# The softmax sums of three head groups merged, inverted once and spread by stream shuffles, in a two-layer vision tower

**Profiler page.** The page is one execution under the profiler, slowest core; times in us unless marked ns, Lnnn a source line. Parts: engine busy times, 40 slices in busy tenths (PEclk is TensorE's granted clock), DMA queues, the critical chain, the costliest instruction groups (busy, mean ns, idle before and its releaser), DMA issues.

```text
span 6445.3 us, 137330 instructions
## 1 busy us (share of the span) xinstructions
PE 5750.3 (89%) x48384; PEld 4425.1 (69%) x48384; DVE 3766.1 (58%) x7488; ACT 2299.5 (36%) x4416; POOL 1518.0 (24%) x1943
## 2 busy tenths in 40 slices
PE   4899998999999999999999999999999999999997
PEld 3666676776776677677766766767766777677665
DVE  1455665556556556556655665565565565566564
ACT  1233333333433333333333333333333333333332
POOL 2222222222222222222222222222222222222221
PEclk7899999999999999999999999999999999999998
DMA  3324334344244244243343342442442432433421
GB/s 59 64 55 79 57 62 74 58 65 70 57 71 68 55 75 65 54 79 62 57 76 57 65 73 56 69 69 56 72 68 54 76 65 54 79 61 58 78 53 30
DMA packets 569074, 411.64 MB, mean 64 GB/s; under 512 B 75642, under 2 KB 568354, under 8 KB 569036
## 3 DMA queue, kind: packets, MB, share of 16 engines
q1 hardware_dynamic: 559052, 407.50, 36.8%
q10 hardware_dynamic: 9984, 3.63, 0.4%
HBM read 154.30 MB, written 19.37 MB: 27 GB/s over the span
## 4 chain that ended last, share of the span: by engine, by line
PE 57%; DVE 20%; issue 13%; DMA 5%; ACT 2%; SPq 1%; POOL 1%; DVEq 0%; POOLq 0%; ACTq 0%
PE ps L431 11%; DVE mx L1085 9%; PE ps L640 8%; PE ps L612 8%; PE ps L480 6%; DMA Qs<-mT 5%; PE ps L651 4%; PE ps L572 3%; DVE inv L1105 3%; PE ps L540 2%; PE ps L541 2%; PE ps L498 2%; DVE n L1046 2%; PE ps L617 2%; DVE st L1028 1%
## 5 line engine op out<-in xcount | busy, mean ns | idle before, releaser
L1085 DVE TENSOR_REDUCE mx<-ps 98x4 f32<-98x788 f32 (+2 forms) x1536 | 1296.9, 866 | 559.5 <-PE ps L576 443.1
L1105 DVE RECIPROCAL inv<-ps 128x396 f32<-128x396 f32 x384 | 1008.6, 2627 | 531.0 <-PE ps L651 530.8
L889 ACT ACTIVATE P<-ps 99x788 f32<-99x788 f32 (+2 forms) x1536 | 1063.5, 741 | 612.0 <-PE ps L617 501.3
L612 PE MATMUL ps<-Qs,Ks 99*99 99x197 bf16 (+2 forms) x6144 | 821.3, 259 | 239.9 <-DVE mx L1085 125.8
L572 PE MATMUL ps<-Ks,Qs 96*98 96x197 bf16 (+2 forms) x6144 | 837.4, 247 | 202.9 <-DVE mx L1085 164.9
L612 PEld LDWEIGHTS ps<-Qs,Ks 99*99 99x99 bf16 (+1 forms) x6144 | 700.0, 137 | 405.6 <-issue 162.3
L572 PEld LDWEIGHTS ps<-Ks,Qs 96*99 96x99 bf16 (+1 forms) x6144 | 651.2, 129 | 369.8 <-DVE mx L1085 256.4
L431 PE MATMUL ps<-w_s,xb 96*98 96x192 f32 (+1 forms) x4096 | 766.1, 341 | 57.5 <-DMA xb<-in_x 57.5
L431 PEld LDWEIGHTS ps<-w_s,xb 96*98 96x98 f32 (+1 forms) x4096 | 724.2, 256 | 91.5 <-issue 57.5
L363 POOL TENSOR_TENSOR O<-O,inv 128x396 f32<-128x396 f32 x384 | 392.4, 1022 | 1659.1 <-DVE inv L1105 1659.1
L1078 DVE TENSOR_TENSOR rest<-ps,parts 96x396 f32<-96x396 f32 x512 | 288.7, 564 | 767.4 <-ACT parts L852 767.4
(11 more groups left out here) (98 smaller groups left out, 7340.1 us busy)
## 6 DMA issues: line engine op xcount, KB each, us to landing
Qs<-parts SPq DMA_DIRECT2D x1536, 74.2 KB, 2.7
Ks<-parts SPq DMA_DIRECT2D x1536, 74.2 KB, 2.7
xb<-in_x SPq DMA_DIRECT2D x384, 196.0 KB, 9.0
xb<-in_x SPq DMA_DIRECT2D x384, 189.0 KB, 10.2
out<-outb SPq DMA_DIRECT2D x256, 73.5 KB
Qs<-mT ACTq DMA_DIRECT2D x256, 13.9 KB
out<-outb SPq DMA_DIRECT2D x128, 0.8 KB
w_s<-in_w SPq DMA_DIRECT2D x1, 582.0 KB
```

Of the source, the lines that this page charges most:

```text
L612: mm = pe.matmul(ps[0:r, 2 * z + h // 2, c0 + lo:c0 + TOK], Ks[s][0:SR + PARTS, hd, tile_cols(2 * b + a)], Qs[s][0:SR + PARTS, hd, image_c ...
L889: nc.scalar.activation(dst, score_slot(u % 2, ROWS[a], lo, TOK - lo), ACT.Exp, scale=SCALE).then_inc(exp_done[s].sem, 1)
L1085: dve.tensor_reduce(mx[0:ROWS[a], b, a, GH * g:GH * (g + 1)].rearrange("p (k h) -> p k h", k=2), score_slot(u % 2, ROWS[a], 0, keys), AX_X ...
L1105: dve.reciprocal(inv[s][g][:, :], ps[:, 4, 0:PT]).then_inc(inverted[s].sem, 1)
```

**Timings so far.**

| what | value |
|---|---|
| time, median of 3 (lowest to highest) | 6456.24 us (6452.88 to 6470.19) |
| the profiled execution: its time, its span | 6447.06 us, 6445.3 us |
| busy: TensorE, VectorE, ScalarE, GpSimd | 89%, 58%, 36%, 24% |
| granted TensorE clock, whole span | 0.938 |
| granted TensorE clock, 3222 to 3229 us; 3229 to 3241 us | 0.65; 1.00 |
| chain that ended last: PE, DVE, issue, DMA | 57%, 20%, 13%, 5% |
| waits of TensorE for row maxima, matmuls of pass 1 and pass 2 | 164.9 us, 125.8 us |

**Task.**

```python
h = concatenate([cls_tok, tok(x)], axis=1)                 # 128 x 197 x 192
h = h + attn(layernorm(h))                                 # causal
h = h + ffn_attn(layernorm(h))                             # q, k, v with top-2 low-rank experts
# in both layers
attn = softmax(score, axis=-1)                             # 12 heads, 197 x 197
out = einsum('bhqk,bhkd->bhqd', attn, v)                   # divided by the sum of its row of exp
out = out.reshape(B, S, 192) @ wo.T
```

**Change tried.** Each group writes its sums to a row of its own: 16 + g, where V has its column of ones, and the other unused rows of the first group get ones too, so that a sum of the three outputs has usable values there. GpSimd adds the three outputs into `tot` (two additions a layer), VectorE inverts `tot` in place, and one stream shuffle for each group copies row 16 + g of every block of 32 rows to all its 32 rows. The three multiplications follow on GpSimd. The six matmuls with `sel`, and the waits that kept PSUM bank 4 free for them, are gone. The diff, cut to its core (what is left out: declarations, the loading of `sel`, and the same changes before and behind the loop):

```diff
@@ -322,7 +321,8 @@
                      (Ks[0][SR:SR + PARTS, :, :], 1.0), (Ks[1][SR:SR + PARTS, :, :], 1.0),
                      (nT2[:, :, :], 1.0), (P[:, :, :], 0.0),
-                     (V[0][:, :, :, HD:HD + 1], 1.0), (V[1][:, :, :, HD:HD + 1], 1.0)]
+                     *[(V[s][:, :, GH * g:GH * (g + 1), HD + g:HD + g + 1], 1.0) for s in range(2) for g in range(GROUPS)],
+                     *[(V[s][:, :, 0:GH, HD + GROUPS:32], 1.0) for s in range(2)]]
             assert len(fills) == N_INIT
             for k, (dst, value) in enumerate(fills):
                 pool.memset(dst, value).then_inc(init_done.sem, 1)
...
@@ -356,6 +356,18 @@
                 hold_wait(pool)
                 pool.tensor_copy((h1k, h2k)[s][:, :, :], (h1, h2)[s][:, :, :]).then_inc(kept[s].sem, 1)
+            def merge(s, n, g):
+
+                pool.wait_ge(av_copied[s].sem, av_copied[s].at(n, 4 if g == 1 else 6))
+                if g == 1:
+                    if later(n):
+                        pool.wait_ge(inverted[s].sem, inverted[s].at(n - 1, GROUPS))
+                else:
+                    pool.wait_ge(merged[s].sem, merged[s].at(n, 1))
+                hold_wait(pool)
+                pool.tensor_tensor(tot[s][:, :], O[s][:, 0, :] if g == 1 else tot[s][:, :], O[s][:, g, :],
+                                   ALU.add).then_inc(merged[s].sem, 1)
+
             def divide(s, n, g):
                 pool.wait_ge(inverted[s].sem, inverted[s].at(n, g + 1))
...
@@ -370,16 +382,18 @@
                 rsqrt(2, i, 0, n2_normed)
                 rsqrt(2, i, 1, n2_normed)
                 if done is not None:
-                    divide(1, done, 2)
+                    merge(1, done, 2)
+                    for g in range(GROUPS):
+                        divide(1, done, g)
                 if att is not None:
                     keep(0, att)
                 cut_chunks(1, i, range(4))
                 if att is not None:
-                    divide(0, att, 0)
+                    merge(0, att, 1)
                 if emb is not None:
                     rsqrt(0, emb, 0, h0_normed)
                 if att is not None:
-                    divide(0, att, 1)
+                    merge(0, att, 2)
                 if emb is not None:
                     rsqrt(0, emb, 1, h0_normed)
                     rsqrt(1, emb, 0, n1_normed)
...
@@ -387,13 +401,13 @@
                 if emb is not None:
                     rsqrt(1, emb, 1, n1_normed)
                 if att is not None:
-                    divide(0, att, 2)
+                    for g in range(GROUPS):
+                        divide(0, att, g)
                 if emb is not None:
                     cut_chunks(0, emb, range(3))
-                divide(1, i, 0)
                 if emb is not None:
                     cut_chunks(0, emb, [3])
-                divide(1, i, 1)
+                merge(1, i, 1)
             def embed(n):
                 for which, used in ((0, h0_normed), (1, n1_normed)):
...
@@ -517,8 +535,6 @@
             def turn_hw(n, reader):
                 pe.wait_ge(hw_done.sem, hw_done.at(n, 1))
-                if later(n):
-                    pe.wait_ge(inverted[1].sem, inverted[1].at(n - 1, GROUPS))
                 pe.wait_ge(reader[0].sem, reader[0].at(reader[1], reader[2]))
                 for t in range(4):
                     pe.transpose(ps[0:ER, 4, t * TR:(t + 1) * TR], hw[:, t, :], id_s[0:TR, 0:TR])
...
@@ -618,7 +634,7 @@
                                            mask_s[0:r, 2 + a, 0:r], start=False, stop=True)
                     mm.then_inc(p2_mm[s].sem, 1)
-            def av(s, n, v, before=None):
+            def av(s, n, v):
...
@@ -626,14 +642,11 @@
                 if v == 0:
                     pe.wait_ge(v_copied[s].sem, v_copied[s].at(n, 2))
                 pe.wait_ge(exp_done[s].sem, exp_done[s].at(n, 2 * v + 2))
-                if v == 1 - s:
+                if v == 1:
                     pe.wait_ge(mT_copied[s].sem, mT_copied[s].at(n, 2))
-                elif v == s:
-                    if before is not None:
-                        pe.wait_ge(inverted[before[0]].sem, inverted[before[0]].at(before[1], GROUPS))
-                else:
-                    pe.wait_ge(av_copied[s].sem, av_copied[s].at(n, v if v >= 4 - s else v - 1))
-                bank = AV_BANK[s][v]
+                elif v >= 2:
+                    pe.wait_ge(av_copied[s].sem, av_copied[s].at(n, v - 1))
+                bank = AV_BANK[v]
                 for a in range(2):
                     lo = ROWS[0] if (s == 0 and a == 1) else 0
                     for h in range(GH):
...
@@ -642,13 +655,6 @@
                                        P[:, (2 * v + a) % 4, h * TOK + lo:(h + 1) * TOK],
                                        start=(a == 0), stop=(a == 1))
                 mm.then_inc(av_mm[s].sem, 1)
-
-            def sums(s, n, g):
-
-                pe.wait_ge(av_copied[s].sem, av_copied[s].at(n, AV_OF_SUM[g]))
-                if g >= 1:
-                    pe.wait_ge(inverted[s].sem, inverted[s].at(n, g))
-                pe.matmul(ps[:, 4, 0:PT], sel_s[:, :], O[s][:, g, :], start=True, stop=True).then_inc(sum_mm[s].sem, 1)
             def embed(n, last):
...
@@ -706,7 +709,6 @@
                 e1 = (0, att) if att is not None else (1, i - 1)
                 project(0, i, 0, (last[0], last[1], 1))
-                p1(sums, 2)
                 if done is not None and att is not None:
                     v1(att, 1)
                 project(0, i, 1, (last[0], last[1], 2))
...
@@ -748,12 +750,10 @@
                 a0(pass2, 3)
                 a0(av, 2)
                 a0(pass2, 4)
-                a0(sums, 0)
                 a0(av, 3)
                 d1(patch, 0, 1, None)
                 a0(pass2, 5)
                 a0(av, 4)
-                a0(sums, 1)
                 d1(patch, 1, 0, (rest_done[1], i, 4))
                 a0(av, 5)
                 pass1(1, i, 0, e1)
...
@@ -765,7 +765,6 @@
                 pass1(1, i, 3, e1)
                 pass1(1, i, 4, e1)
                 d1(second, 0)
-                a0(sums, 2)
                 pass1(1, i, 5, e1)
                 v2(i, 1, (h0_normed, emb, 2) if emb is not None else (rest_done[1], i, 4))
                 pass1(1, i, 6, e1)
...
@@ -785,17 +784,15 @@
                 av(1, i, 0)
                 d1(qk1, 0)
                 pass2(1, i, 2)
-                av(1, i, 1, e1)
+                av(1, i, 1)
                 d1(qk1, 1)
                 pass2(1, i, 3)
                 av(1, i, 2)
                 d1(qk1, 2)
-                sums(1, i, 0)
                 pass2(1, i, 4)
                 av(1, i, 3)
                 d1(qk1, 3)
                 pass2(1, i, 5)
-                sums(1, i, 1)
                 av(1, i, 4)
                 d1(v1, 0)
                 av(1, i, 5)
...
@@ -1097,12 +1093,17 @@
                 link(dve_max[s], n, dve.tensor_copy(p[:, :, 1, :], mxr[:, :, :]))
                 dve.tensor_tensor(p[:, :, 2, :], mxr[:, :, :], p[:, :, 1, :], ALU.subtract).then_inc(max_parts[s].sem, 1)
-            def invert(s, n, g):
-
-                dve.wait_ge(sum_mm[s].sem, sum_mm[s].at(n, g + 1))
+            def invert(s, n):
+
+                dve.wait_ge(merged[s].sem, merged[s].at(n, 2))
+                hold_wait(dve)
+                dve.reciprocal(tot[s][:, :], tot[s][:, :]).then_inc(turned[s].sem, 1)
+                dve.wait_ge(turned[s].sem, turned[s].at(n, 1))
                 if later(n):
-                    dve.wait_ge(divided[s].sem, divided[s].at(n - 1, g + 1))
-                dve.reciprocal(inv[s][g][:, :], ps[:, 4, 0:PT]).then_inc(inverted[s].sem, 1)
+                    dve.wait_ge(divided[s].sem, divided[s].at(n - 1, GROUPS))
+                hold_wait(dve)
+                for g in range(GROUPS):
+                    dve.stream_shuffle(inv[s][g][:, :], tot[s][:, :], [HD + g] * 32).then_inc(inverted[s].sem, 1)
             def add(s, n, b):
                 res, dst = (h1k, h2) if s == 0 else (h2k, outb)
...
@@ -1193,7 +1194,7 @@
                 a0(maximum, 1)
                 a0(maximum, 2)
                 if done is not None:
-                    invert(1, done, 2)
+                    invert(1, done)
                 a0(maximum, 3)
                 a0(maximum, 4)
                 a0(maximum, 5)
...
@@ -1210,10 +1211,8 @@
                 a0(max_cut, 1, m0)
                 remainder(1, i, 2, r1)
                 remainder(1, i, 3, r1)
-                a0(invert, 0)
                 d1(stats_h0, emb, 0)
                 d1(norm_h0, emb, 0)
-                a0(invert, 1)
                 maximum(1, i, 0)
                 maximum(1, i, 1)
                 maximum(1, i, 2)
...
@@ -1223,6 +1222,7 @@
                 maximum(1, i, 4)
                 maximum(1, i, 5)
                 max_cut(1, i, 0, m1)
+                a0(invert)
                 d1(stats_n1, emb, 0)
                 maximum(1, i, 6)
                 d1(norm_n1, emb, 0)
...
```

(41 more changed lines are left out.)

**Estimate beforehand.** TensorE was taken to set the pace, except in two stretches where it waits for VectorE's row maxima; 4.3 + 2.4 - 3.3 = 3.4 us for each of 62 bodies, or 210 us, gave 6665 us, range 6530 to 6770.

**After the run.** The kernel now needs 7.3% more time.

The changed kernel took 6933.92 us (6930.5 to 6937.9), beside 6461.18 us for the kernel before on the same chip: a ratio of 1.0732, with a 95% interval of 1.0718 to 1.0746. It is slower by 7.3%, in the direction that was forecast, but by 473 us where 210 were forecast (6665 us), and above the range of 6530 to 6770.

A forecast was written before the change was run, and what follows sets the result against it.

The forecast's parts named there:

- TensorE would pay the inversion nearly in full: Layer-two maxima, behind the first cut: VectorE has no gap, so one reciprocal and three shuffles cost 4.3 us a body.
- the forecast's sum: Per body 4.3 + 2.4 - 3.3 = 3.4 us, for each of 62 bodies, or 210 us slower.
- Shuffles at the price of an elementwise operation: Both inversions: no row has a shuffle, so each was priced as a 396-column elementwise operation, 0.57 us.
- The layer-two output projection would come 2.4 us later: Layer-two inversion: three more shuffles, then three divisions, hold the projection from 3256.9 to about 3259.3 us.
- Removing the broadcast matmuls was worth about 0.67 us each: Six broadcasts go; five stand where TensorE is the limit, gaining 5 x 0.67 = 3.3 us; the sixth gives nothing.
- the term for the layer-two maxima stretch: Layer-one inversion behind the first cut of maxima: 2.6 + 3 x 0.57 = 4.3 us, nearly all paid by TensorE.
- GpSimd's four additions: On GpSimd: four additions of about 1 us are hidden, as it is 24% busy.
- The granted clock: TensorE: longer gaps may leave it more often at its lower clock; shorter shuffles would work the other way; no size.
- The stretch of the layer-two tail: Layer-two tail: projection 2.4 us later, less one broadcast, 1.7 us a body.
- The strongest way to the other side: Maxima slack absorbs most inversion (1.5 us lost, not 6.7); broadcasts' 3.3 us win: about 6345 us; over 0.3% faster 0.13.

**Why the prediction was right in direction and wrong in size.**

The main cause of the slowdown is the place of the layer-one inversion: VectorE now inverts in the middle of the layer-two maxima, where TensorE waits for VectorE. With that inversion alone moved behind the last maximum of the stretch, the changed kernel took 6334 us, 1.7% less than the kernel before, where the change as made took 7.3% more.

The forecast was right about these points:

- **TensorE would pay the inversion nearly in full.** It was priced at 4.3 us a body. The kernel before with 4.72 us of useless reciprocals in that place took 409 us more, and TensorE's waits for maxima rose by 279 us, 4.4 us in each of 64 bodies. (The loop runs 61 bodies, not 62, and three more stand outside it; the forecast's sum hardly changes by that.)
- **Shuffles at the price of an elementwise operation.** 0.57 us was assumed; the trace has 0.595 us for one and 0.50 us from start to start, and 0.26 us between the reciprocal and the first. With the inversion moved late, shuffles took 0.59 to 0.75 us. The inversion held VectorE for 4.4 to 4.7 us. The Trainium skill, "VectorE: DVE Perf Modes", section "Rules for kernel authors", puts a shuffle of 2048 elements a partition at about 2400 ns; by columns that would be an estimate of 0.46 us for 396, and the trace agrees roughly with its 0.50.
- **The layer-two output projection would come 2.4 us later.** It came 6.7 us behind the start of the layer-two reciprocal against 4.1, which is 2.6 us, just behind GpSimd's third multiplication.
- **Removing the broadcast matmuls was worth about 0.67 us each.** The stretches with four of them got 3.6 us shorter, where 4 x 0.67 = 2.7 us was forecast. About 0.9 us of the 3.6 is idle time of TensorE, which went with its waits for the transfer of maxima into Q (79 us in the kernel before, 18 now). No run took out the broadcasts alone.

The step that failed is the term for the layer-two maxima stretch, "4.3 us, nearly all paid": it measured 8.2 us (29.45 against 21.23). Two things were missing from it, and the second one reaches into the layer-two tail as well.

- **A collision of GpSimd with VectorE.** The forecast held GpSimd's four additions to be hidden, as GpSimd is only 24% busy, and did not ask what runs beside GpSimd's work. The three layer-one multiplications now come in a row, at the moment when VectorE normalizes n1 from SBUF to SBUF in float32. These two operations took 3.31 us in place of 0.67 and ended 0.41 us behind the third multiplication. With only the multiplications moved ahead of the power before them, they took 0.67 us, the stretch 26.80 us, and the kernel 4.4% more than before, not 7.3%. The Trainium skill, "SBUF — State Buffer", section "SBUF: two separate sides", states that VectorE in a two-port mode and GpSimd contend for a shared pair of ports which one of them holds for a whole instruction while the other blocks; the trace agrees with the blocking, since a VectorE operation of 0.38 us took 3.02 here and ended 0.1 us behind GpSimd's. It goes further, since VectorE stayed blocked over three GpSimd instructions in a row. That is not the rule: with the multiplications moved ahead, a waiting VectorE operation got in behind the first of them, after 1.07 us, and what decides between the two was not tested. The same collision happens in layer two (1.35 us against 0.67), with one of GpSimd's additions; with that addition put first, 36 us came back.
- **The granted clock.** The forecast named it and gave it no number. TensorE spent 27.3 us of a body at the lower level (1.2 GHz) against 10.4 before. Removing 384 broadcasts at 0.67 us should have taken 257 us from its busy time; it rose by 65 us, so the same work ran 322 us longer. The kernel with the useless reciprocals shows what one new gap of about 5 us in each body does: 102 us more busy time with identical matmuls. Moving the multiplications out of the collision gave back another 48 us. The largest part of the 322 us lies elsewhere, in the layer-two tail: TensorE's busy time there is 20.4 us a body against 17.5, for fewer matmuls, some 180 us in all.

The terms close the account of the two profiles: waits for maxima +433 us, waits for normalized tiles +43, the same matmuls at a lower clock +322, broadcasts gone -257, waits for the transfer into Q -62; together +479, against 485 us between the spans. About 280 of the 433 us are the insertion, which the useless reciprocals reproduce, and 156 the collision, which moving the multiplications gives back.

The stretch of the layer-two tail lost 3.25 us where 1.7 was forecast (a projection 2.4 us later, less one broadcast). Against a body of the kernel before whose tail ran at the full clock, the loss is 4.1 us: the projection comes 2.6 us later, and what follows takes 1.4 us more, as the projection's first twelve matmuls take 3.68 us in place of 2.15. The mean loss is smaller, because the kernel before has the lower clock there too in 20 of 57 bodies. The second collision is not the larger part: removing it made the tail 0.27 us shorter.

The lower clock in that tail is a cost of the change itself and not of the inversion's place. All four kernels of the change have 10.2 us at the lower level there in each body, also the two that are faster than the kernel before, and the kernel with the useless reciprocals has 0.2. This is why the kernel with the inversion moved is still at a granted clock of 0.897, and why its busy time is 71 us below the kernel before and not 257. What lowers the clock there stays open. The wait of 1.3 us for a maximum ahead of it stands in the kernel before as well, and no run put back the broadcast or the old layer-two inversion alone.

The strongest way to the other side was put at 6345 us, by slack in the maxima. There is no such slack. The kernel with the inversion moved came to nearly that time, 6334 us, but that is a coincidence: the inversion then stands where VectorE waits anyway.

**What to carry to other kernels.**

When a change trades several short operations for one long one, price it by where the long one stands: work on a lightly loaded engine costs nothing in one place and its full length in another, and one line of order decided here between +7.3% and -1.7%. Before GpSimd work is called hidden, look at what VectorE does beside it: the trace of the kernel before already had a VectorE operation pair at 1.06 us beside a GpSimd copy and at 0.67 us without it. And where the slow engine's wait opens a gap of some microseconds in front of TensorE, add the clock to the price: VectorE work of 302 us in all cost 409. The lower clock can also come in a stretch that the change seems to touch little, so compare the granted clock stretch by stretch.

**What the runs showed of the hardware that was not expected.**

- Two float32 operations of VectorE with per-partition scalars, SBUF to SBUF, take 0.67 us alone. Beside a running GpSimd operation the first ends about 0.1 us behind it, and the pair 0.4 us. In the kernel before, with a copy that ends at 3213.85 us:

```profile
3213.03 0.82 POOL L357 COPY h2k<-h 99x768 f32<-99x768 f32 x1
...
3213.19 1.06 DVE L1046 TENSOR_SCALAR n<-h,mv,rstd 99x192 f32<-99x192 f32 x2
```

- In the changed kernel three GpSimd operations in a row did not let VectorE in between them, in 62 bodies; one instruction took 3.02 us where its median is 0.376 us. With the three operations placed earlier, VectorE got in behind the first. The maxima, which read PSUM, show no such lengthening beside the layer-two multiplications (1.85 us for two, at 3276.30 us of the changed kernel), and neither does the stream shuffle, which ran at 0.60 us beside them.
- A gap of about 5 us in a body of 98 us moved TensorE's time at the lower clock level from 10.4 to 16.8 us a body, with the same matmuls.
- A wait of 1.3 us in front of TensorE does not decide alone what the clock does: the same wait is in the layer-two tail of all six kernels, and the time at the lower level there is 10.2 us in each body of four of them, and 2.4 and 0.2 us on average in the other two.
